# One-row mask matmuls fed by DMA, VectorE's small operations reordered, and two of them moved to GpSimd

## The chip, the cores and the metric

The kernel runs on one core of a Trainium2 chip. The metric is the device time of one execution in microseconds; lower is better. Before the change the median of three runs is 731.53 us (729.45 to 731.60).

The engines are named as the profile names them: PE is TensorE (PEld its weight loads), DVE is VectorE, ACT is ScalarE, POOL is GpSimd, SP is SyncE, which here only issues DMAs.

## The reference

The block takes 64 batches of 128 tokens with 128 features, a context of 77 rows of 96 features per batch, and a mask of 77 flags per batch.

```python
x = x + tanh(g_xattn) * xattn(layernorm(x), ctx, mask, Wq, Wk, Wv, Wo)
x = x + tanh(g_ffn)   * moe(layernorm(x), Wg, W11, W12, W2)

# xattn: 16 heads of 8 features
scores = einsum('bhid,bhjd->bhij', q, k) * hd ** -0.5
scores = where(mask[:, None, None, :], scores, -finfo.max)
out = softmax(scores) @ v, heads joined, @ Wo
# layernorm: (x - mean) / sqrt(var + 1e-5), no gain
# moe: softmax gate over 8 experts, the best 2 of each token,
#      weights divided by (their sum + 1e-8),
#      expert e: (silu(x @ W11[e]) * (x @ W12[e])) @ W2[e]
```

## The kernel before, in words

There are three stages. The attention stage works batch by batch: one batch is one tile of 128 token rows. It also routes the tokens and scatters each normalised token row twice (for its two experts) into `expert_in` in DRAM. The expert stage then runs 135 tiles of 128 scattered rows through their experts, and the closing stage adds the two weighted expert rows to each token.

The attention stage is a software pipeline over steps `s`. In step `s` each engine works on several batches at once, each at its own lag: `s.has(k)` asks if batch `s + k` exists. So step `s` computes scores and their maximum for batch `s` (lag 0), exponentials, transposes and the product with the values for batch `s - 1`, the output projection and first statistics of the second layer norm for `s - 2` and `s - 3`, the gate for `s - 5` and `s - 6`, ranks for `s - 7`, and the scatters for `s - 8`; and ahead of it, statistics of the first layer norm for `s + 4`, normalising for `s + 3`, and queries, keys and values for `s + 2`. Steps run from -4 to 71; steps 12 to 55 are a hardware loop of 4 steps a turn, the others are written out. Each engine runs its own list of instructions in the order of the code and waits for semaphores of the others; `need(engine, s, signal, step)` is a wait for what `signal` counts up to that step. Ring buffers have 2 or 4 slots (`s.par`, `s.slot`).

What the change touches:

- **The mask** (line 788). ScalarE turns the mask into `mask_b`, 0 or a huge negative number, the same on all 128 partitions (line 693). For each of 4 groups of 4 heads, a matmul with `first_b` as weights (a row of ones in partition 0, zeros elsewhere) puts the mask row into all rows of `ps_s`, repeated for 4 heads (308 columns). The score matmuls (line 793) add to it. Each of these uses only 32 rows, those of its group, and three of them make one group's score (high and low parts of queries and keys).
- **Layer norm statistics**. VectorE makes mean and variance `mv` (lines 933 to 965), then `neg_mean` (975) and `vare`, the variance plus epsilon (976). GpSimd makes `rstd = vare ** -0.5` (639) and `shift = neg_mean * rstd` (642). ScalarE normalises with them.
- **GpSimd's step**: low part of the spread keys `kbd` (329), values spread by heads `vbd` (632), `rstd`, `shift`, routing (`row8`, `prow`, token numbers in `pay`, `nextrow`; 648 to 661), and two indirect DMAs that scatter (665).
- **VectorE's step**: adds the attention output to `x_all` (912), copies gate scores and ranks `lrt` (920), sums the destination rows `dest` (930), statistics, `max`, `reciprocal` (946), normalised output `onorm` (959, for which TensorE's transposes at 816 wait), `max_index`, `pick`, the row maximum `smax` (990), its subtraction (998), and the split of keys and queries into high and low parts (1010, 1013, 329).
- **SyncE's queue**: at the start it issues loads of the weights, of all of `x` (4 MB) and of the expert weights (3 MB), then seven padding tiles (line 533); after that it has nothing to do until the expert stage.

Of the kernel before, what the change touches and what calls it, by code (L numbers as in the profile page):

```python
# [5 lines left out]
P = 128  # L6
# [8 lines left out]
HEADS = 16  # L15
# [14 lines left out]
def flamingo_block(nc, x, ctx_in, mask, g_xattn, g_ffn, wq, wk, wv, wo, wg, w11, w12, w2, out):  # L30
# [20 lines left out]
    with ExitStack() as es:  # L51
# [65 lines left out]
        first_b = sb("first_b", [P, P], BF16)  # L117
# [22 lines left out]
        neg_half = sb("neg_half", [P, 2])  # L140
        unmasked = sb("unmasked", [P, 1])
# [10 lines left out]
        dest = sb("dest", [P, 2, TOPK], U32)  # L152
# [6 lines left out]
        s_mask = sem("s_mask")  # L159
        s_ctx = [sem(f"s_ctx{i}") for i in range(UNROLL)]  # L160
# [163 lines left out]
        EARLY, VALUES, ROUTING = 5, 6, 10  # L324
# [7 lines left out]
        with ExitStack() as ps_es:  # L332
# [180 lines left out]
            @block.sync  # L513
            def _(sp):
                def load_x(k):
                    sp.dma_start(x_all[:, XC[k]:XC[k + 1], :],
                                 x[XC[k]:XC[k + 1], :, :].rearrange("b t d -> t b d")).then_inc(s_x[k], 16)

                for dst, src in ((wk_s[0:C, :], wk), (wv_s[0:C, :], wv), (wq_s[:, :], wq)):
                    sp.dma_start(dst, src).then_inc(s_w, 16)  # L520
                load_x(1)
                for dst, src in ((wo_s[:, :], wo), (wg_s[:, :], wg)):
                    sp.dma_start(dst, src).then_inc(s_wo, 16)
                for k in range(2, XN):
# [14 lines left out]
                for row in ends:  # L539
                    sp.dma_start(expert_in[bass.ds(row, P), :], padrow[:, :]).then_inc(s_tail, 16)  # L540
                sp.wait_ge(s_tail, (TILES_PAD + E) * 16)
                experts_sync(sp)

            @block.gpsimd
            def _(pool):
                pool.memset(ident[:, :], 0.0).then_inc(const_early, 1)
                pool.memset(band[:, :], 1.0).then_inc(const_early, 1)
                pool.memset(neg_half[:, :], -0.5)
                pool.wait_ge(const_early, 2)
# [10 lines left out]
                def constants_of_values():  # L560
# [3 lines left out]
                    pool.memset(first_b[:, :], 0.0).then_inc(const_pool, 1)  # L564
                    pool.wait_ge(const_pool, 3)
                    pool.memset(first_b[0:1, :], 1.0).then_inc(const_pool, 1)
# [10 lines left out]
                    pool.wait_ge(const_pool, 5)  # L577
# [38 lines left out]
                def step(s):  # L616
# [45 lines left out]
                    if s.has(-8):  # L662

                        for c in range(TOPK):
                            pool.indirect_dma_start(out=expert_in[:, :],  # L665
                                                    out_offset=bass.IndirectOffsetOnAxis(ap=dest[:, s.par(-8), c:c + 1], axis=0),
                                                    in_=pay[:, s.slot(-8), c, :], in_offset=None).then_inc(scat[s.slot(-8)], 16)
# [95 lines left out]
            def _(pe):  # L763
# [3 lines left out]
                def step(s):  # L767
# [3 lines left out]
                    if s.at(0):  # L771
                        pe.wait_ge(mask_done, 1)
# [4 lines left out]
                    if s.has(0):  # L777
# [103 lines left out]
            def _(dve):  # L881
# [12 lines left out]
                def step(s):  # L894
# [27 lines left out]
                    need(dve, s, m8_kept, -2)  # L922
                    need(dve, s, wo_taken)
                    if s.has(-8):

                        need(dve, s, prow_done, -1)
                        if s.looped or s.has(-10):
                            dve.wait_ge(scat[s.slot(-10)], (s.turn(-10) + 1) * (TOPK * 16))
                        with nc.allow_low_precision(reason="one term is not zero, a whole number below 2 ** 24"):
                            dve.tensor_reduce(out=dest[:, s.par(-8), :], in_=prow[:, s.par(-8), :, :], axis=AX_X,  # L930
# [3 lines left out]
                    if s.has(-6):  # L934

                        dve.max(out=m8[:, s.par(-6), :], in_=lrt[:, s.par(0), 0, :]).then_inc(max8_done, 1)
                    if s.has(4):

                        if not s.looped and s.n(4) in XC[1:3]:
                            dve.wait_ge(s_x[XC.index(s.n(4))], 16)  # L940
                        dve.bn_stats(out=bnst[:, s.par(0), 0, :], in_=rows(x_all, s, 4)).then_inc(bn1_done, 1)
                    if s.has(-2):

                        need(dve, s, pv_done, -1)
                        o = ps_ao[:, 0:HEADS * VW].rearrange("p (h d) -> p h d", d=VW)
                        dve.reciprocal(out=rden[:, s.par(0), :], in_=o[:, :, HD]).then_inc(rden_done, 1)
                    if s.has(-6):
                        need(dve, s, pick_done, -2)
                    if not s.has(-2):
                        if s.has(4):  # L950
                            need(dve, s, bn1_done)
                        if s.has(-3):
                            need(dve, s, bn2_done)
                        if s.has(-6):
                            need(dve, s, max8_done)
                    if s.has(-2):

                        need(dve, s, rden_done)
# [12 lines left out]
                    if s.has(4) or s.has(-3):  # L971

                        need(dve, s, mv_done)
                        k = s.slot(0)
# [180 lines left out]
```

## Time and profile before

| what | before |
|---|---|
| median of 3 runs | 731.53 us |
| lowest and highest | 729.45, 731.60 us |
| the profiled execution | 729.68 us, span 727.9 us |
| granted TensorE clock, mean | 0.937 of full speed |
| busy, share of the span | PE 86%, DVE 79%, POOL 69%, ACT 59% |
| start, 0 to 40 us | PE busy 25.6, DVE 22.6, POOL 20.5 us; DMA engines busy 88% |
| attention, 100 to 400 us | PE busy 300.0, DVE 279.9, POOL 234.7, ACT 224.1 us (of 300) |
| end of attention, 440 to 460 us | PE busy 4.0, DVE 5.1, POOL 14.4 us (of 20) |
| experts, 460 to 680 us | PE busy 202.9, POOL 170.9, DVE 154.0 us (of 220) |

The span is the time from the first to the last instruction in the trace; the time of the run is a little longer. The stages are seen in the slices of the page: loading until about 36 us, attention until about 460 us, experts until about 690 us. A matmul's end in the trace is modelled, so start to start is the surer measure of TensorE. The idle time "issue" is time for which the profile shows nothing that was waited for.

### The profile page before, as it was taken

To read this page: it belongs to the slowest core of one execution; us is meant where nothing else is said; L and a number is where in the kernel's file an instruction comes from. 1 tells how busy PE (TensorE), PEld (TensorE's weight loads), DVE (VectorE), ACT (ScalarE), POOL (GpSimd) and SP (SyncE) were. 2 spreads that over 40 slices of the span, in tenths; PEclk is the share of its full clock that TensorE was granted. 3 is DMA by queue.
4 is the path that set the end of the run, shared out by engine and by line. 5 is a ranking of instruction groups with operands and counts; after the bars stand their busy time and mean duration, and the time that the engine had idled before them with its cause. 6 is when DMAs were issued, how large, how long until landed. Compare 5 with 4: busy or idle time off the path is not lost. (4 is left out here: it accounts for less than half of the span.)

```text
span 727.9 us, 21559 instructions
## 1 busy us (share of the span) xinstructions
PE 628.5 (86%) x5915; PEld 584.8 (80%) x5916; DVE 577.1 (79%) x1889; ACT 427.2 (59%) x1052; POOL 505.8 (69%) x973
## 2 busy tenths in 40 slices
PE   3999999999999999999999982099999999999300
PEld 2799999999999999999999882099999999998300
DVE  4688999999999999999999953557787778666377
ACT  5467777777777777777777652134444444444064
POOL 5533777877777777777787766538888888878500
PEclk9999999999999999999999985589999999999755
DMA  8900111111111111111111000223333333322099
GB/s 228 293 18 18 36 38 35 37 39 39 35 35 36 35 39 39 39 35 35 33 39 35 24 19 28 63 68 90 91 87 87 87 88 89 88 81 84 28 353 339
DMA packets 60552, 54.76 MB, mean 75 GB/s; under 512 B 9262, under 2 KB 51059, under 8 KB 60513
## 3 DMA queue, kind: packets, MB, share of 16 engines
q1 hardware_dynamic: 44224, 30.18, 14.5%
q0 software_dynamic: 8416, 17.06, 7.0%
q10 hardware_dynamic: 7872, 7.06, 3.4%
q8 instruction: 18, 0.29, 0.2%
q14 instruction: 22, 0.17, 0.1%
HBM read 32.01 MB, written 22.71 MB: 75 GB/s over the span
## 5 line engine op out<-in xcount | busy, mean ns | idle before, releaser
L665 POOL DMA_INDIRECT expert_in<-pay,dest x128 | 130.2, 1018 | 53.2 <-issue 52.4
L410 POOL DMA_INDIRECT expert_out<-ye,to x135 | 137.0, 1015 | 31.1 <-POOL to L406 18.2
L447 PE MATMUL ps_s<-xeT,w1e 128*128 128x128 f32 x1080 | 145.8, 279 | 1.4 <-issue 1.1
L447 PEld LDWEIGHTS ps_s<-xeT,w1e 128*128 128x128 f32 x1080 | 132.9, 194 | 3.9 <-issue 3.2
L850 PE MATMUL ps_ao<-vbd,probT 128*128 128x54 f32 x1024 | 124.2, 276 | 0.0
L850 PEld LDWEIGHTS ps_ao<-vbd,probT 128*128 128x128 f32 x1024 | 121.3, 195 | 1.2
L426 ACT ACTIVATE sg<-ps_s 128x256 f32<-128x256 f32 x135 | 51.7, 383 | 90.3 <-PE ps_s L447 90.3
L491 DVE TENSOR_TENSOR ff<-sg,ps_s 128x256 f32<-128x256 f32 x135 | 56.9, 421 | 54.8 <-ACT sg L426 40.8
L998 DVE TENSOR_TENSOR prob<-ps_s,smax 128x1024 f32<-128x1024 f32 (+1 forms) x128 | 96.4, 794 | 2.2
L721 ACT ACTIVATE vkq<-ps_t 128x461 f32<-128x461 f32 x64 | 35.6, 557 | 103.1 <-PE ps_t L805 98.1
L990 DVE TENSOR_REDUCE smax<-ps_s 128x16 f32<-128x1232 f32 x64 | 91.5, 1430 | 2.3 <-PE ps_s L793 2.3
L715 ACT ACTIVATE prob<-prob 128x1232 f32<-128x1232 f32 x64 | 77.9, 1217 | 0.1
L505 DVE TENSOR_SCALAR w1e<-w_s 128x512 f32 x135 | 72.8, 540 | 4.9 <-PE ps_s L447 3.4
L639 POOL TENSOR_TENSOR rstd<-vare,neg_half 128x2 f32<-128x2 f32 x71 | 50.6, 713 | 29.5 <-DVE vare L976 29.2
L329 POOL TENSOR_TENSOR kbd<-kq_low,khead 128x308 fp32r<-128x308 f32 x64 | 46.5, 727 | 24.5 <-DVE kq_low L1013 23.2
L788 PE MATMUL ps_s<-mask_b,first_b 128*128 (+1 forms) x256 | 45.8, 301 | 1.6 <-ACT q_high L737 1.6
L406 POOL TENSOR_TENSOR to<-xe,no_row 128x1 uint32<-128x1 uint32 x135 | 33.1, 245 | 16.7 <-DVE ye L498 14.1
L458 PE MATMUL ps_ao<-w_s,ff 128*128 x272 | 42.3, 278 | 0.5 <-DVE ye L498 0.5
L724 ACT ACTIVATE probT<-ps_ao 128x512 f32<-128x512 f32 x64 | 37.9, 593 | 6.2 <-PE ps_ao L816 6.2
L816 PE MATMUL ps_ao<-ident,prob 128*128 128x128 f32 x256 | 39.0, 276 | 2.7 <-DVE onorm L959 2.7
L458 PE MATMUL ps_bw<-w_s,ff 128*128 x268 | 40.9, 276 | 0.0
L855 PE MATMUL ps_ao<-vbd,probT 104*128 104x72 f32 x256 | 40.5, 282 | 0.0
(152 smaller groups left out, 1586.5 us busy)
## 6 DMA issues: line engine op xcount, KB each, us to landing
xe<-expert_in SPq DMA_DIRECT2D x135, 66.0 KB
yk<-expert_out SPq DMA_DIRECT2D x32, 256.0 KB, 6.0
ctxT<-in_ctx ACTq DMA_DIRECT2D x64, 96.0 KB
out<-x_all SPq DMA_DIRECT2D x16, 256.0 KB, 5.9
expert_out<-ye,to POOLq DMA_INDIRECT x135
w_s<-in_L_ffn_W SPq DMA_DIRECT2D x2, 1024.0 KB, 11.0
expert_in<-pay,dest POOLq DMA_INDIRECT x128, 2.4
w_s<-in_L_ffn_W SPq DMA_DIRECT2D x8, 128.0 KB, 6.0
```

Of the source, the lines that this page charges most:

```text
L410: pool.indirect_dma_start(out=expert_out[:, :], out_offset=bass.IndirectOffsetOnAxis(ap=to[:, s.slot(-3), :], axis=0), in_=ye[:, s.slot(-3 ...
L426: act.activation(sg[:, s.par(0), :], ps_h[:, s.slot(0), 0:I], ACT.Silu).then_inc(silu_done, 1)
L447: last = pe.matmul(ps_h[:, s.slot(0), c * P:(c + 1) * P], w1e[:, s.slot(0), c * P:(c + 1) * P], xeT[:, s.slot(0), :], start=True, stop=True)
L458: last = pe.matmul(ps_y[s.par(0)][:, 0:D], ff[:, s.slot(-2), c * P:(c + 1) * P], w2_s[:, bass.ds(e, 1), c, :].rearrange("p a n -> p (a n)" ...
L491: dve.tensor_tensor(out=ff[:, s.slot(0), :], in0=sg[:, s.par(0), :], in1=ps_h[:, s.slot(0), I:2 * I], op=ALU.mult).then_inc(f_done, 1)
L505: dve.tensor_scalar(out=w1e[:, s.slot(2), :], in0=w1_s[:, bass.ds(e, 1), :].rearrange("p a n -> p (a n)"), scalar1=1.0, scalar2=None, op0= ...
L639: pool.tensor_tensor(out=rstd[:, k, :], in0=vare[:, k, :], in1=neg_half[:, :], op=ALU.pow).then_inc(rstd_done, 1)
L665: pool.indirect_dma_start(out=expert_in[:, :], out_offset=bass.IndirectOffsetOnAxis(ap=dest[:, s.par(-8), c:c + 1], axis=0), in_=pay[:, s. ...
L715: act.activation(prob[:, s.par(-1), :], prob[:, s.par(-1), :], ACT.Exp).then_inc(exp_done, 1)
L850: pe.matmul(ps_o[:, :, 2 * c * VW:2 * (c + 1) * VW], probT[:, c * P:(c + 1) * P], vb[:, 0, 2 * c:2 * c + 2, :].rearrange("p h d -> p (h d) ...
L990: dve.tensor_reduce(out=smax[:, s.par(0), :].rearrange("p (g h) -> p g h", g=GROUPS), in_=sc, axis=AX_X, op=ALU.max).then_inc(max_done, 1)
L998: last = dve.tensor_tensor(out=part, in0=sc[:, :, :, lo:hi], in1=top.to_broadcast([P, GROUPS, HPG, hi - lo]), op=ALU.subtract)
```

## The change

The mask: `first_b` is gone. SyncE copies, for each batch, its mask row from partitions 0, 32, 64 and 96 of `mask_b` into a ring of four slots, `mrow`, on the same four partitions; the slot is free once the scores of four steps earlier are done. Each of the four mask matmuls now has a single row as contraction: weights `ones_b[r:r+1]`, moving data `mrow[r:r+1]`, with r the first row of its group. TensorE waits for the slot's semaphore, and no longer for `mask_done`, which SyncE waits for instead. In SyncE's list the copies come after all loads and ahead of the padding.

VectorE: `reciprocal` and the statistics for lag 4 move ahead of `dest`; the waits for its own results now stand in front of `onorm`; `neg_mean` and `vare` are removed. `dest` has four slots, and waits for the scatters of lag -12 instead of -10.

GpSimd: two memsets at the start, and two `tensor_tensor` in each step, which add epsilon and multiply by -1, ahead of `rstd`.

```diff
+        mrow = sb("mrow", [P, UNROLL, M], BF16)
-        first_b = sb("first_b", [P, P], BF16)
...
             # SyncE, after the expert weights' loads
+                def step(s):
+                    if s.has(4):
+                        need(sp, s, sc_done)
+                        src = mask_b[0:P:GR, bass.ds(s.n(4), 1), :] if s.looped else mask_b[0:P:GR, s.n(4):s.n(5), :]
+                        sp.dma_start(mrow[0:P:GR, s.slot(4), :], src.rearrange("p a m -> p (a m)")).then_inc(s_mrow[s.slot(4)], 16)
+                sp.wait_ge(mask_done, 1)
+                run(sp, attend, step)
...
             # GpSimd
+                pool.memset(eps_t[:, :], LN_EPS)
+                pool.memset(minus_t[:, :], -1.0)
...
                         k = s.slot(0)
+                        need(pool, s, mv_done)
+                        pool.tensor_tensor(out=vare[:, k, :], in0=mv[:, k, :, 1], in1=eps_t[:, :], op=ALU.add).then_inc(var_done, 1)
+                        pool.tensor_tensor(out=neg_mean[:, k, :], in0=mv[:, k, :, 0], in1=minus_t[:, :], op=ALU.mult)
                         need(pool, s, var_done)
...
             # TensorE
-                        pe.wait_ge(mask_done, 1)
...
                         need(pe, s, sub_done, -1)
-                        bias = mask_b[:, bass.ds(s.n(0), 1), :] if s.looped else mask_b[:, s.n(0):s.n(1), :]
+                        pe.wait_ge(s_mrow[s.slot(0)], (s.turn(0) + 1) * 16)
 
                         for g in range(GROUPS):
-                            pe.matmul(ps_s[:, g, 0:SW], first_b[:, :], bias.to_broadcast([P, HPG, M]), start=True, stop=False)
+                            r = g * GR
+                            pe.matmul(ps_s[:, g, 0:SW], ones_b[r:r + 1, :],
+                                      mrow[r:r + 1, s.slot(0), :].unsqueeze(1).to_broadcast([1, HPG, M]), start=True, stop=False)
...
             # VectorE
                     need(dve, s, m8_kept, -2)
+                    if s.has(-2):
+
+                        need(dve, s, pv_done, -1)
+                        o = ps_ao[:, 0:HEADS * VW].rearrange("p (h d) -> p h d", d=VW)
+                        dve.reciprocal(out=rden[:, s.par(0), :], in_=o[:, :, HD]).then_inc(rden_done, 1)
+                    if s.has(4):
...
+                        dve.bn_stats(out=bnst[:, s.par(0), 0, :], in_=rows(x_all, s, 4)).then_inc(bn1_done, 1)
                     need(dve, s, wo_taken)
                     if s.has(-8):
 
                         need(dve, s, prow_done, -1)
-                        if s.looped or s.has(-10):
-                            dve.wait_ge(scat[s.slot(-10)], (s.turn(-10) + 1) * (TOPK * 16))
+                        if s.looped or s.has(-12):
+                            dve.wait_ge(scat[s.slot(-12)], (s.turn(-12) + 1) * (TOPK * 16))
...
-                        dve.tensor_scalar(out=neg_mean[:, k, :], in0=mv[:, k, :, 0], scalar1=-1.0, scalar2=None, op0=ALU.mult)
-                        dve.tensor_scalar(out=vare[:, k, :], in0=mv[:, k, :, 1], scalar1=LN_EPS, scalar2=None,
-                                          op0=ALU.add).then_inc(var_done, 1)
```

How the lists of instructions change. SyncE's list at the end of its loads, before:

```order
L526 DMA w_s<-in_L_ffn_W 128x8x256
L527 DMA w_s<-in_L_ffn_W 128x8x256
L529 DMA w_s<-in_L_ffn_W 128x2x128 x8
L533 DMA expert_in<-padrow 128x132 x7
L536 TENSOR_LOAD eint
```

and now (`w_s` are the expert weights, `mrow` the mask rows):

```order
L529 DMA w_s<-in_L_ffn_W 128x8x256
L530 DMA w_s<-in_L_ffn_W 128x8x256
L532 DMA w_s<-in_L_ffn_W 128x2x128 x8
L539 DMA mrow<-mask_b 4x77 x16
L281 UNCONDITIONAL_BRANCH
```

The mask rows of the first 16 batches stand directly behind the last weight loads, and the padding has moved behind all 64 mask rows.

GpSimd's list for one step with all lags at work, before:

```order
L329 TENSOR_TENSOR kbd<-kq_low,khead 128x308
L632 TENSOR_TENSOR vbd<-vkq,vhead 128x32x8
L639 TENSOR_TENSOR rstd<-vare,neg_half 128x2
L642 TENSOR_TENSOR shift<-neg_mean,rstd 128x2
L648 TENSOR_TENSOR row<-lrt,nextrow 128x8
L650 TENSOR_TENSOR prow<-pick,row 128x16
L657 TENSOR_TENSOR pay<-pay,turn_add 128x2
L661 TENSOR_TENSOR nextrow<-nextrow,lrt 128x8
L665 DMA expert_in<-pay,dest 67456x132 x2
```

and now:

```order
L332 TENSOR_TENSOR kbd<-kq_low,khead 128x308
L644 TENSOR_TENSOR vbd<-vkq,vhead 128x32x8
L651 TENSOR_TENSOR vare<-mv,eps_t 128x2
L652 TENSOR_TENSOR neg_mean<-mv,minus_t 128x2
L654 TENSOR_TENSOR rstd<-vare,neg_half 128x2
L657 TENSOR_TENSOR shift<-neg_mean,rstd 128x2
L663 TENSOR_TENSOR row<-lrt,nextrow 128x8
L665 TENSOR_TENSOR prow<-pick,row 128x16
L672 TENSOR_TENSOR pay<-pay,turn_add 128x2
L676 TENSOR_TENSOR nextrow<-nextrow,lrt 128x8
L680 DMA expert_in<-pay,dest 67456x132 x2
```

Two operations have come in between `vbd` and `rstd`; the rest keeps its order.

## Rows read from the trace of the kernel before

**Rows 1.** List of waits, 100 to 400 us: us in total, times, longest.
```profile
POOL expert_in L665 <- issue: 37.6, 94, 0.5
POOL rstd L639 <- DVE vare L976: 8.9, 47, 0.2
DVE x_all L912 <- PE ps_bw L874: 6.7, 26, 0.4
```

**Rows 2.** Timeline of TensorE, one step: start us, us, engine, instruction.
```profile
205.16 0.69 PE L788 MATMUL ps_s<-mask_b,first_b 128*128 x4
205.78 0.56 PE L793 MATMUL ps_s<-kbd,q_high 32*128 32x308 f32 x8
206.41 0.49 PE L802 MATMUL ps_t<-wv_s,ctxT 96*128 96x128 f32 x2
...
211.52 0.71 PE L788 MATMUL ps_s<-mask_b,first_b 128*128 x4
```

**Rows 3.** Timeline of GpSimd, one step and the `vbd` two steps on.
```profile
206.96 0.64 POOL L632 TENSOR_TENSOR vbd<-vkq,vhead 128x256 f32<-128x256 f32 x1
207.79 0.72 POOL L639 TENSOR_TENSOR rstd<-vare,neg_half 128x2 f32<-128x2 f32 x1 [0.18 <-DVE vare L976]
208.59 0.19 POOL L642 TENSOR_TENSOR shift<-neg_mean,rstd 128x2 f32<-128x2 f32 x1
208.74 0.20 POOL L648 TENSOR_TENSOR row<-lrt,nextrow 128x8 f32<-128x8 f32 x1
...
209.31 0.19 POOL L657 TENSOR_TENSOR pay<-pay,turn_add 128x2 uint32<-128x2 uint32 x1
209.65 0.20 POOL L661 TENSOR_TENSOR nextrow<-nextrow,lrt 128x8 f32<-128x8 f32 x1
...
219.75 0.63 POOL L632 TENSOR_TENSOR vbd<-vkq,vhead 128x256 f32<-128x256 f32 x1
```

**Rows 4.** Timeline of TensorE from the start.
```profile
18.37 1.19 PE L788 MATMUL ps_s<-mask_b,first_b 128*128 128x308 bf16 x4 [0.76 <-ACT q_high L737]
...
24.63 1.19 PE L788 MATMUL ps_s<-mask_b,first_b 128*128 128x308 bf16 x4 [0.87 <-ACT q_high L737]
25.74 0.89 PE L793 MATMUL ps_s<-kbd,q_high 32*128 32x308 f32 x8
...
39.51 0.71 PE L788 MATMUL ps_s<-mask_b,first_b 128*128 128x308 bf16 x4
...
51.76 0.69 PE L788 MATMUL ps_s<-mask_b,first_b 128*128 128x308 bf16 x4
```

**Rows 5.** Timeline of SyncE's DMA issues.
```profile
22.30 8.15 SPq L529 DMA_DIRECT2D w_s<-in_L_ffn_W  x8
30.50 4.86 SPq L533 DMA_DIRECT2D expert_in<-padrow  x7
```

**Rows 6.** DMA issues from 0 to 8 and 28 to 31 us: KB, median us to landing.
```profile
wk_s<-in_L_xattn_Wk SPq DMA_DIRECT2D x1, 48.0 KB, 2.2
...
w_s<-in_L_ffn_W SPq DMA_DIRECT2D x3, 128.0 KB, 5.0
expert_in<-padrow SPq DMA_DIRECT2D x1, 66.0 KB, 4.0
```

**Rows 7.** Timeline of VectorE and GpSimd in step 4, ahead of the scatters.
```profile
51.08 0.47 DVE L329 TENSOR_TENSOR kbd<-kq_high,khead 128x308 fp32r<-128x308 f32 x1
51.96 0.35 DVE L912 SCALAR_TENSOR_TENSOR x_all<-ps_bw,gains,x_all 128x128 f32<-128x128 f32 x1 [0.41 <-PE ps_bw L867]
...
51.31 0.80 POOL L329 TENSOR_TENSOR kbd<-kq_low,khead 128x308 fp32r<-128x308 f32 x1 [2.57 <-DVE kq_low L1013]
```

**Rows 8.** Timeline from 404 us, and the list of waits from 415 to 490 us.
```profile
404.54 0.71 POOL L329 TENSOR_TENSOR kbd<-kq_low,khead 128x308 fp32r<-128x308 f32 x1
...
405.20 0.64 POOL L632 TENSOR_TENSOR vbd<-vkq,vhead 128x256 f32<-128x256 f32 x1
...
405.28 0.60 DVE L976 TENSOR_SCALAR vare<-mv 128x2 f32<-128x2 f32 x1
...
POOL rstd L639 <- DVE vare L976: 3.8, 3, 2.1
```

More of the change, by code:

```diff
@@ L140, in flamingo_block @@
         neg_half = sb("neg_half", [P, 2])
+        eps_t = sb("eps_t", [P, 2])
+        minus_t = sb("minus_t", [P, 2])
         unmasked = sb("unmasked", [P, 1])
@@ L151, in flamingo_block @@
         prow = sb("prow", [P, 2, TOPK, E])
-        dest = sb("dest", [P, 2, TOPK], U32)
+        dest = sb("dest", [P, UNROLL, TOPK], U32)
         ustri = sb("ustri", [P, P], BF16)
@@ L159, in flamingo_block @@
         s_mask = sem("s_mask")
+        s_mrow = [sem(f"s_mrow{i}") for i in range(UNROLL)]
         s_ctx = [sem(f"s_ctx{i}") for i in range(UNROLL)]
@@ L323, in flamingo_block @@
         XN = len(XC) - 1
-        EARLY, VALUES, ROUTING = 5, 6, 10
+        EARLY, VALUES, ROUTING = 5, 4, 8
         def spread_keys(eng, s, lag, part):
@@ L576, in constants_of_values @@
                                        base=0, pattern=[[0, NC_B], [-KB, HPC]], channel_multiplier=1).then_inc(const_pool, 1)
-                    pool.wait_ge(const_pool, 5)
+                    pool.wait_ge(const_pool, 3)
                     pool.affine_select(out=w, in_=w, compare_op=ALU.is_ge, fill=0.0,
@@ L665, in step @@
                             pool.indirect_dma_start(out=expert_in[:, :],
-                                                    out_offset=bass.IndirectOffsetOnAxis(ap=dest[:, s.par(-8), c:c + 1], axis=0),
+                                                    out_offset=bass.IndirectOffsetOnAxis(ap=dest[:, s.slot(-8), c:c + 1], axis=0),
                                                     in_=pay[:, s.slot(-8), c, :], in_offset=None).then_inc(scat[s.slot(-8)], 16)
@@ L922, in step @@
                     need(dve, s, m8_kept, -2)
+                    if s.has(-2):
[3 more added lines that the diff above has]
+                    if s.has(4):
+                        if not s.looped and s.n(4) in XC[1:3]:
+                            dve.wait_ge(s_x[XC.index(s.n(4))], 16)
+                        dve.bn_stats(out=bnst[:, s.par(0), 0, :], in_=rows(x_all, s, 4)).then_inc(bn1_done, 1)
                     need(dve, s, wo_taken)
@@ L926, in step @@
                         need(dve, s, prow_done, -1)
-                        if s.looped or s.has(-10):
-                            dve.wait_ge(scat[s.slot(-10)], (s.turn(-10) + 1) * (TOPK * 16))
+                        if s.looped or s.has(-12):
+                            dve.wait_ge(scat[s.slot(-12)], (s.turn(-12) + 1) * (TOPK * 16))
                         with nc.allow_low_precision(reason="one term is not zero, a whole number below 2 ** 24"):
-                            dve.tensor_reduce(out=dest[:, s.par(-8), :], in_=prow[:, s.par(-8), :, :], axis=AX_X,
+                            dve.tensor_reduce(out=dest[:, s.slot(-8), :], in_=prow[:, s.par(-8), :, :], axis=AX_X,
                                               op=ALU.add).then_inc(dest_done, 1)
@@ L936, in step @@
                         dve.max(out=m8[:, s.par(-6), :], in_=lrt[:, s.par(0), 0, :]).then_inc(max8_done, 1)
+                    if s.has(-2):
+                        need(dve, s, rden_done)
                     if s.has(4):
[L939 to L946, printed above, removed]
+                        need(dve, s, bn1_done)
+                    if s.has(-3):
+                        need(dve, s, bn2_done)
                     if s.has(-6):
                         need(dve, s, pick_done, -2)
[L949 to L955, printed above, removed]
+                        need(dve, s, max8_done)
                     if s.has(-2):
-                        need(dve, s, rden_done)
                         dve.tensor_tensor(out=onorm[:, s.par(-2), :, :], in0=o[:, :, 0:HD],
@@ L970, in step @@
                         dve.max_index(out=ix8[:, s.par(-6), :], in_max=m8[:, s.par(-6), :], in_values=lrt[:, s.par(0), 0, :]).then_inc(ix8_done, 1)
-                    if s.has(4) or s.has(-3):
-                        need(dve, s, mv_done)
-                        k = s.slot(0)
-                        dve.tensor_scalar(out=neg_mean[:, k, :], in0=mv[:, k, :, 0], scalar1=-1.0, scalar2=None, op0=ALU.mult)
-                        dve.tensor_scalar(out=vare[:, k, :], in0=mv[:, k, :, 1], scalar1=LN_EPS, scalar2=None,
-                                          op0=ALU.add).then_inc(var_done, 1)
                     if s.has(-6):
```

4 lines of the change are left out of this document (1 added, 3 removed).

## The prediction

> **What bounds the kernel now.** I read the page's shares first, then the chain of waits, then the long middle stage step by step. The chain that ended last covers only the closing stage, so it says nothing about this change. The engine shares in the attention stage are all high, and the list of waits between 100 and 400 us holds almost nothing [rows 1]: GpSimd's two scatters sit behind an idle of 37.6 us in 94 cases (0.40 each) that the profile puts down to nothing, GpSimd's `rstd` waits 8.9 us in 47 steps for VectorE's `vare` (0.19 a step), and VectorE's first operation waits 6.7 us in 26 cases for TensorE. So three engines run nearly level and their steps must be laid out one by one.
>
> TensorE: one step goes from 205.16 to 211.52, 6.36 us, with no gap [rows 2]. The four mask matmuls L788 hold the queue for 0.62 us (to 205.78); the twelve score matmuls L793 on 32-row strips need 0.63 us together (205.78 to 206.41), that is 0.21 per four.
>
> GpSimd: from one `vbd` to the one two steps on is 219.75 - 206.96 = 12.79, so 6.395 us a step [rows 3]. In this step it idles only between the end of `vbd` (207.60) and `rstd` (207.79). The idle before each scatter has one length every time, so I count it as work. GpSimd's own floor is then 6.395 less the part of that gap that is a wait. A following operation that waits for nothing starts 0.15 after the one before (`shift` 208.59, `row` 208.74), some 0.05 before its end; so `rstd` could start at 207.55 in place of 207.79, and the floor is 6.395 - 0.24 = 6.155. The busy share of GpSimd, 69% on the page, hides this.
>
> So TensorE sets the pace, and GpSimd is 0.24 a step behind it.
>
> **The mask rows by DMA: the start.** The first score matmuls run at 18.37 [rows 4]. In the changed kernel they wait for the first mask row. SyncE issues these rows only behind its eight `w2` loads, and its queue is held up: the `w2` issues run from 22.30 to 30.45, and only then comes what follows, at 30.50 [rows 5]. That next DMA, the padding, landed 4.0 us after issue, and the loads just ahead of it 5.0 [rows 6]. A mask row is tiny (four rows of 154 bytes) but stands in the same queue behind the same loads, so I give it the padding's 4.0: it lands at 34.5. Its bounds are 2.2 (what `wk_s` took on an empty queue [rows 6], giving 32.7) and 5.0 (35.5). TensorE works in order, so nothing behind that matmul can go ahead. Cost: 34.5 - 18.37 = 16.1 us (14.3 to 17.1). Nothing hides it; what the first mask matmuls waited for before (mask conversion, constants) and the two more memsets of GpSimd lie far ahead of 34.5.
>
> The Trainium skill (DMA: Bandwidth & Descriptors, "Why a DMA increments its semaphore by 16 and not by 1") says that only the DMA engines which a transfer uses post its completion. By that rule a four-row transfer would wait for the backlog of few engines and could come nearer to the lower bound, and the sum would be up to 1.8 us lower; no row here shows a four-row transfer on this queue.
>
> **The mask matmuls.** Four matmuls of one row each, on four strips, instead of four over 128 rows. Nearest row: four score matmuls on four strips take 0.21. Saving 0.62 - 0.21 = 0.41 a step (bounds 0, if they do not run side by side, and 0.62). Where it counts: in the first two steps matmuls are slower (L788 to L793 is 25.74 - 24.63 = 1.11 [rows 4]), so 0.41 x 1.11 / 0.62 = 0.73 each, and 0.4 in the third: 1.9 us. In steps 3 to 7, before the scatters, the pace is (51.76 - 39.51) / 2 = 6.13 [rows 4], GpSimd is idle for long (2.57 us before `kbd` [rows 7]), and VectorE waits 0.41 for TensorE at 51.96 [rows 7]: these five steps get the whole cut, 5 x 0.41 = 2.1 us. From step 8 on it counts only if GpSimd lets it.
>
> **VectorE's order.** `reciprocal` and the first statistics move ahead of `dest`; they fill pauses of about 0.1. Two operations go. VectorE is waiting for TensorE in about half of the steps already [rows 1], so this opens slack and is worth nothing by itself: 0. If it all counted, it would only keep VectorE from becoming the bound when TensorE gets shorter. The scatter wait moved from lag 10 to lag 12 ends no wait in the list [rows 1]: 0.
>
> **Two more operations on GpSimd.** `vare` and `neg_mean` now stand between `vbd` and `rstd`. Their input `mv` is ready before `vbd` ends, so the wait of 0.24 goes and their time comes. `vare` could start at 207.55, `neg_mean` 0.15 later, `rstd` 0.15 after that (207.85), by when `vare` has been done for 0.1. That is 0.30 for 0.24: +0.06 a step. Lower bound 0 (they cost what the wait cost); upper bound, each like `pay` to `nextrow`, 209.65 - 209.31 = 0.34 with waits in between: 0.68 - 0.24 = +0.44. A second thing comes on top: VectorE, freed of its wait, moves ahead of GpSimd, and its two-operand work meets GpSimd's. Where that happens now, GpSimd's `kbd` takes 0.80 beside VectorE's `kbd` [rows 7], and 0.71 where it runs alone, as at 404.54 [rows 8]. So +0.09. I take 0.15 a step. Queued behind the new pair are `rstd`, `shift` (for ScalarE's normalising), the routing operations and both scatters; all start that much later. From step 8 to 64 that is 57 x 0.15 = 8.6 us (0 to 25).
>
> The Trainium skill (Perfetto Trace Analysis, "Optimizing Scalar/DVE Operations") warns that GpSimd and VectorE share a port into SBUF, so that moving work between these two might not help. By that rule, the trace agrees: VectorE's `vare` at 405.28 takes 0.60, not 0.16, and ends at 405.88, just after GpSimd's `vbd` (405.20 + 0.64) [rows 8].
>
> **The drain.** Between 415 and 490 us GpSimd waits three times, 3.8 us together, for `vare` [rows 8], as the last steps are short of work. With GpSimd the late one, it finds its inputs ready there. I take 3.0 of the 3.8 back (0 to 3.8). The expert and closing stages are untouched.
>
> **Sum.** Against the profiled execution's own 729.7 us (span 727.9 and 1.8 around it): + 16.1 - 1.9 - 2.1 + 8.6 - 3.0 = +17.7, so 747.4. That execution is 1.85 below the median of the runs shown; as the runs reach from 729.45 to 731.6, I add about half of that: 748.
>
> **The rivals.**
> 1. GpSimd's pair is dear: each costs 0.34, at the upper bound, 57 x 0.44 = 25 instead of 8.6: 764. For it: new waits on its own results; against it: already ended waits cost nothing at `row`.
> 2. Cheap pair and early row: landing at 32.7, no loss in the steps, the whole 3.8 in the drain: 729.7 + 14.3 - 1.9 - 2.1 - 3.8 = 736, or 737 on the median's scale. For it: the pair fits the old wait; against it: all three ends at once.
> 3. The other side, faster: GpSimd isn't near its limit. If the 0.40 before each scatter is slack and not work, the pace from step 8 is TensorE's, 0.41 shorter: 729.7 + 16.1 - 1.9 - 2.1 - 57 x 0.41 = 718, or 719 on the median's scale. For it: between 100 and 400 us TensorE is busy 100%, GpSimd 78% (the table above). Against it: this idle never changes its length. It decides once the step falls under 6.395 - 12.1 / 57 = 6.18 us.
> 4. The one-row matmuls don't run side by side (the change doesn't do what it says): no 1.9 and no 2.1, the rest as in the forecast: 752.
>
> **How the numbers follow.** Forecast 0.57, rival 1 0.16, rival 2 0.11, rival 3 0.08, rival 4 0.08. Everything but rival 3 is slower. A measurement of this kernel tells about 0.3% (2.2 us) from no change; between rival 3 and 737 some 0.02 falls there. So faster 0.08, same 0.02, slower 0.90. The range goes from above rival 2 (739) to below rival 1 (761).
>
> **What would show it.** Right: the first score group starts near 34.5 with the mask row's landing ahead of it, and TensorE idle until then; L788's successor to L793 takes some 0.2; GpSimd's step is 6.45 to 6.6 with no wait before `vare`, and TensorE shows gaps of about 0.5 a step. Wrong: a first score group near 18, a GpSimd step under 6.4, or GpSimd operations between `vbd` and `rstd` over 0.5 long.

## The result, and the profile after

The changed kernel takes 749.26 us (median of 4 runs, 747.91 to 750.73) against 731.39 us for the kernel before on the same chip. The ratio is 1.026, with a 95% interval of 1.024 to 1.028: 2.6% slower, some 18 us. The forecast was 748 us with a range of 739 to 761.

The profiled execution of the changed kernel is its slowest (750.73 us, span 749.0), so its span is 21.1 us above that of before, which is one of its kernel's fastest (729.68 us). From corresponding operations in the two traces this divides as follows. The marks are GpSimd's `vbd` in step 9, the first step with the scatters in full swing, the one in step 62, which is the last, and the first load of scattered rows by SyncE.

| stretch | before | after | difference |
|---|---|---|---|
| start to `vbd` of step 9 | 79.20 | 90.74 | +11.5 |
| the next 53 steps | 338.72 (6.391 each) | 349.41 (6.593 each) | +10.7 |
| drain, to the first load of the expert stage | 53.68 | 51.54 | -2.1 |
| expert and closing stage, to the end of the span | 256.3 | 257.3 | +1.0 |

**The start.** These are TensorE's and SyncE's timelines of the changed kernel, start us, us, engine, instruction, with the idle time ahead and its releaser in brackets. They answer to [rows 4, 5].

```profile
34.62 0.45 PE L803 MATMUL ps_s<-mrow,ones_b 1*128 1x308 bf16 x4 [16.57 <-DMA mrow<-mask_b]
34.64 0.94 PE L809 MATMUL ps_s<-kbd,q_high 32*128 32x308 f32 x8
...
39.94 0.45 PE L803 MATMUL ps_s<-mrow,ones_b 1*128 1x308 bf16 x4 [0.98 <-DVE kbd L332]
...
48.17 0.31 PE L803 MATMUL ps_s<-mrow,ones_b 1*128 1x308 bf16 x4
```

```profile
22.70 7.86 SPq L532 DMA_DIRECT2D w_s<-in_L_ffn_W  x8
30.60 11.11 SPq L539 DMA_DIRECT2D mrow<-mask_b  x6
```

The first mask row is issued at 30.60, behind the weight loads, and TensorE stands still for 16.57 us until it has landed. The first scores start at 34.62 in place of 18.37.

**The steady steps.** The list of waits of the changed kernel, 100 to 400 us (us in total, times, longest), answers to [rows 1]. The first line here is of the kernel before: it heads its list, and [rows 1] do not show it.

```profile
ACT vkq L721 <- PE ps_t L805: 66.5, 44, 1.7
```

```profile
ACT xn L719 <- POOL shift L657: 41.8, 43, 1.2
...
DVE x_all L928 <- PE ps_bw L890: 21.1, 42, 0.8
PE ps_ao L832 <- ACT prob L730: 20.5, 39, 0.8
```

Before, ScalarE waited 1.5 us a step for TensorE, and the others hardly at all. Now everybody waits but GpSimd (the list does put 5.5 us of its idle before scatters to ScalarE, but in pieces of the same 0.3 that it has before every second scatter): ScalarE for GpSimd's `shift`, about 1 us a step, TensorE for ScalarE behind that, and VectorE for TensorE. A chain like this is read from its far end, and at that end stands the engine that waits for nothing. GpSimd's timeline for one step (and the `vbd` of the next one), answering to [rows 3], with VectorE's in the same stretch below it:

```profile
208.98 0.63 POOL L644 TENSOR_TENSOR vbd<-vkq,vhead 128x256 f32<-128x256 f32 x1
209.57 0.22 POOL L651 TENSOR_TENSOR vare<-mv,eps_t 128x2 f32<-128x2 f32 x1
209.76 0.19 POOL L652 TENSOR_TENSOR neg_mean<-mv,minus_t 128x2 f32<-128x2 f32 x1
209.91 0.84 POOL L654 TENSOR_TENSOR rstd<-vare,neg_half 128x2 f32<-128x2 f32 x1
...
215.61 0.63 POOL L644 TENSOR_TENSOR vbd<-vkq,vhead 128x256 f32<-128x256 f32 x1
...
209.78 0.39 DVE L1020 TENSOR_TENSOR kq_low<-vkq,kq_high 128x205 fp32r<-128x205 f32 x1
210.10 0.47 DVE L332 TENSOR_TENSOR kbd<-kq_high,khead 128x308 fp32r<-128x308 f32 x1
```

The new pair sits back to back, and `rstd` starts 0.93 after `vbd` does; before it was 0.83. It also takes 0.84 and not 0.72, while VectorE works on `kq_low` and `kbd`. The step is 6.63 long; this is the form of three steps in four, and the fourth takes about 6.53.

**The mask matmuls.** TensorE's timeline, one step, answering to [rows 2]:

```profile
210.84 0.31 PE L803 MATMUL ps_s<-mrow,ones_b 1*128 1x308 bf16 x4
210.88 0.55 PE L809 MATMUL ps_s<-kbd,q_high 32*128 32x308 f32 x8
211.27 0.30 PE L809 MATMUL ps_s<-kbd,kq_low 32*128 32x308 f32 x4
211.50 0.49 PE L818 MATMUL ps_t<-wv_s,ctxT 96*128 96x128 f32 x2
```

The four mask matmuls hold the queue for 0.04 us in place of 0.62; the twelve score matmuls still need 0.62. They cost next to nothing: by their modelled ends, 0.31 after their start, they run beside the score matmuls too.

### The profile page after: what moved, and what is told of

Read it like the earlier page. It is cut to its first block and busy times, and to the rows that moved or that the text cites. A ratio compares the mean times of both kernels' runs of the same rounds, so it can differ in the third digit from the quotient of the medians.

```text
span 749.0 us, 21835 instructions
## 1 busy us (share of the span) xinstructions
PE 604.5 (81%) x5915; PEld 572.9 (76%) x5916; DVE 550.8 (74%) x1747; ACT 433.8 (58%) x1052; POOL 532.4 (71%) x1115
## 5 line engine op out<-in xcount | busy, mean ns | idle before, releaser
L413 POOL DMA_INDIRECT expert_out<-ye,to x135 | 139.6, 1034 | 30.5 <-POOL to L409 18.8
L866 PE MATMUL ps_ao<-vbd,probT 128*128 128x54 f32 x1024 | 122.1, 273 | 0.0
L508 DVE TENSOR_SCALAR w1e<-w_s 128x512 f32 x135 | 62.5, 463 | 5.1 <-PE ps_s L450 3.4
L832 PE MATMUL ps_ao<-ident,prob 128*128 128x128 f32 x256 | 42.2, 288 | 29.5 <-ACT prob L730 27.8
L832 PEld LDWEIGHTS ps_ao<-ident,prob 128*128 128x128 f32 x256 | 27.6, 143 | 39.8 <-ACT prob L730 28.1
L736 ACT ACTIVATE vkq<-ps_t 128x461 f32<-128x461 f32 x64 | 34.6, 540 | 40.4 <-PE ps_t L821 40.3
L719 ACT ACTIVATE xn<-x_all,shift,rstd 128x128 f32 (+1 forms) x64 | 31.6, 494 | 44.8 <-POOL shift L657 44.3
L654 POOL TENSOR_TENSOR rstd<-vare,neg_half 128x2 f32<-128x2 f32 x71 | 54.8, 772 | 0.0
L928 DVE SCALAR_TENSOR_TENSOR x_all<-ps_bw,gains,x_all 128x128 f32 (+1 forms) x64 | 22.5, 351 | 36.9 <-PE ps_bw L890 34.3
L760 ACT ACTIVATE pay<-xn 128x256 f32<-128x256 f32 x64 | 26.9, 421 | 34.9 <-DMA expert_in<-pay,dest 34.9
L409 POOL TENSOR_TENSOR to<-xe,no_row 128x1 uint32<-128x1 uint32 x135 | 30.8, 228 | 17.9 <-DVE ye L501 14.9
```

The costliest lines, as they stand in the source:

```text
L413: pool.indirect_dma_start(out=expert_out[:, :], out_offset=bass.IndirectOffsetOnAxis(ap=to[:, s.slot(-3), :], axis=0), in_=ye[:, s.slot(-3 ...
L508: dve.tensor_scalar(out=w1e[:, s.slot(2), :], in0=w1_s[:, bass.ds(e, 1), :].rearrange("p a n -> p (a n)"), scalar1=1.0, scalar2=None, op0= ...
L832: last = pe.transpose(dst[:, (c % 4) * P:(c % 4 + 1) * P], pr[:, c * P:(c + 1) * P], ident[:, :])
L866: pe.matmul(ps_o[:, :, 2 * c * VW:2 * (c + 1) * VW], probT[:, c * P:(c + 1) * P], vb[:, 0, 2 * c:2 * c + 2, :].rearrange("p h d -> p (h d) ...
```

## The experiments

Each kernel ran in three rounds beside the kernel before; ratios are to that kernel, with their 95% intervals. "Pace" is the mean time from one `vbd` of GpSimd to the next over the 53 steps of the table above, in the profiled execution.

**1. The mask part alone** (label only_mask). The kernel before, with these lines and their set-up:

```diff
+                        sp.dma_start(mrow[0:P:GR, s.slot(4), :], ...).then_inc(s_mrow[s.slot(4)], 16)
...
-                            pe.matmul(ps_s[:, g, 0:SW], first_b[:, :], bias.to_broadcast([P, HPG, M]), start=True, stop=False)
+                            r = g * GR
+                            pe.matmul(ps_s[:, g, 0:SW], ones_b[r:r + 1, :],
+                                      mrow[r:r + 1, s.slot(0), :].unsqueeze(1).to_broadcast([1, HPG, M]), start=True, stop=False)
```

> The kernel before with the mask part alone (mask rows by DMA in SyncE's queue, one-row matmuls); VectorE's order and its two operations for variance and negative mean as before. Theory (the late first row costs 14 us at step 3, and GpSimd's own step of 6.16 us is the bound once TensorE is shorter): the start is as in the changed kernel, first scores near 34.6; from step 8 the pace falls from 6.39 to 6.15 to 6.25, 55 x 0.2 = 11 us back, so about 731 to 735. Rival 1 (VectorE's two small operations stay stuck behind GpSimd's values operation, so the wait of 0.2 remains): pace 6.39, 743. Rival 2 (the idle before a scatter is slack, and GpSimd is no bound): pace 6.0 or less, 722.

Measured: 744.9 us, ratio 1.020 (1.017 to 1.023). The pace is 6.383, as before, though TensorE has lost 0.58 us of work a step. The theory, which gave the steps 0.2 back, is refuted, and rival 1 holds. GpSimd's and VectorE's timelines of this kernel show why:

```profile
205.76 0.63 POOL L644 TENSOR_TENSOR vbd<-vkq,vhead 128x256 f32<-128x256 f32 x1
...
205.81 0.62 DVE L988 TENSOR_SCALAR neg_mean<-mv 128x2 f32<-128x2 f32 x1
206.35 0.15 DVE L989 TENSOR_SCALAR vare<-mv 128x2 f32<-128x2 f32 x1
...
206.58 0.72 POOL L651 TENSOR_TENSOR rstd<-vare,neg_half 128x2 f32<-128x2 f32 x1 [0.18 <-DVE vare L989]
```

VectorE's `neg_mean`, 0.16 us of work where nothing holds it, starts just after `vbd` and ends with it, 0.62 later. So `vare` ends 0.1 after `vbd` does, and `rstd` starts 0.2 after it, in all 47 steps between 100 and 400 us. A shorter TensorE step alone doesn't remove that wait. VectorE is in it as well as GpSimd: it waits for nobody in this stretch and is busy for 287.8 of 300 us, the 0.4 or so of standing still in each step included. The two engines hold each other at 6.383; how much VectorE's own list adds to that, this run can't tell. Experiments 6 and 7 get the pair out of the way of `vbd`.

**2. The two operations on GpSimd alone** (label only_pool).

```diff
-                        dve.tensor_scalar(out=neg_mean[:, k, :], in0=mv[:, k, :, 0], scalar1=-1.0, scalar2=None, op0=ALU.mult)
-                        dve.tensor_scalar(out=vare[:, k, :], in0=mv[:, k, :, 1], scalar1=LN_EPS, scalar2=None,
-                                          op0=ALU.add).then_inc(var_done, 1)
+                        pool.tensor_tensor(out=vare[:, k, :], in0=mv[:, k, :, 1], in1=eps_t[:, :], op=ALU.add).then_inc(var_done, 1)
+                        pool.tensor_tensor(out=neg_mean[:, k, :], in0=mv[:, k, :, 0], in1=minus_t[:, :], op=ALU.mult)
```

> The kernel before with only the two small operations moved to GpSimd. Theory (GpSimd becomes the bound by its own instructions): start unchanged, pace from step 8 at 6.45 to 6.6 in place of 6.39, so 55 x 0.06 to 0.2 = +3 to +11 us: 735 to 742. Rival (the slower pace of the changed kernel comes from VectorE meeting GpSimd because TensorE is shorter, not from the two operations): pace 6.4, 731 to 733.

Measured: 734.88 us, ratio 1.005 (1.003 to 1.007), just under the expected range. The pace is 6.510, in the slowest of ten executions. In the first ten steps of the stretch it is 6.455, that is 0.06 above before, and 6.52 later.

**3. VectorE's order alone** (label only_order).

```diff
+                        dve.reciprocal(out=rden[:, s.par(0), :], in_=o[:, :, HD]).then_inc(rden_done, 1)
...
+                        dve.bn_stats(out=bnst[:, s.par(0), 0, :], in_=rows(x_all, s, 4)).then_inc(bn1_done, 1)
                     need(dve, s, wo_taken)
...
-                        if s.looped or s.has(-10):
+                        if s.looped or s.has(-12):
```

> The kernel before with only VectorE's new order, four slots for the destinations and the scatter wait at lag 12. Theory (VectorE has slack, TensorE is the bound): no change, 731 within 1.5 us. Rival (the order shortens the way from TensorE's last matmul to the normalised output, on which the pace hangs): 55 x 0.1 to 0.2 less, 720 to 726.

Measured: 729.47 us, ratio 0.997 (0.994 to 0.999). The pace is 6.396, unchanged. With the long mask matmuls the step doesn't hang on this order. The median lies 1.8 us lower, just outside the 1.5 expected, and 0.8 of it is there by step 9.

**4. The first four mask rows early** (label row_early). The changed kernel, with the rows for batches 0 to 3 issued by ScalarE:

```diff
-                    if s.has(4):
+                    if s.looped or s.has(4) and s.n(4) >= 4:   # SyncE
...
+                    if not s.looped and -2 <= s.n(0) <= 1:      # ScalarE
+                        r = s.n(2)
+                        act.dma_start(mrow[0:P:GR, r, :], mask_b[0:P:GR, r:r + 1, :].rearrange("p a m -> p (a m)")).then_inc(s_mrow[r], 16)
```

> The changed kernel, but the first four mask rows are issued by ScalarE, one a step from step -2 on, right behind the mask conversion; SyncE issues the rest. Theory (the late first row is the whole loss of the start): first scores back near 19, everything else as in the changed kernel, so 749.3 less 14 to 16: 733 to 736. Rival (the loads keep the DMA engines so busy that a row on the other queue lands late too, 5 us or more after issue): first scores at 20 to 25, 738 to 742.

Measured: 737.0 us, ratio 1.009 (1.006 to 1.012). TensorE's timeline:

```profile
19.31 0.45 PE L807 MATMUL ps_s<-mrow,ones_b 1*128 1x308 bf16 x4 [0.87 <-ACT q_high L756]
```

The first scores no longer wait for a mask row. It was issued at 12.17, so it landed within 7.1 us; how much sooner, the trace doesn't show. Step 9 is reached at 74.81 in place of 90.74, 15.9 us earlier, and the pace is the same 6.598. The median falls by 12.3 us and not by the 14 to 16 expected: in the profiled pair 15.7 are still there at the last `vbd`, 14.0 at the first load of the expert stage and 13.6 at the end. So the late row costs 16 us at its place. What follows gives 2 of it back in this pair, by what mechanism is open; the rest of the difference to 12.3 is that the changed kernel's profiled execution lies 1.5 above its median.

**5. The same rows by SyncE, ahead of the expert weights** (label row_mid). The changed kernel, with these lines; the later list starts at row 4:

```diff
+                sp.wait_ge(mask_done, 1)
+                for r in range(UNROLL):
+                    sp.dma_start(mrow[0:P:GR, r, :], mask_b[0:P:GR, r:r + 1, :].rearrange("p a m -> p (a m)")).then_inc(s_mrow[r], 16)
                 sp.dma_start(w1_s[:, :, 0:I], w11.rearrange("e h i -> h e i")).then_inc(s_wffn, 16)
```

> The changed kernel, but SyncE issues the first four mask rows ahead of the expert weights' loads, behind the loads of x, at about 16.4 us. Theory (a small transfer lands only when what stands in front of it in its queue has landed): the x load issued last before it took 12 us to land, so the first rows land at 25 to 28 and the first scores start then, 7 to 9 us earlier than at 34.6: 740 to 743. Rival (only the issue was late, a row itself lands in 4 us or less whatever stands ahead): first scores at 20.5 or earlier, 735.

Measured: 741.47 us, ratio 1.015 (1.011 to 1.019). SyncE's and TensorE's timelines:

```profile
16.73 5.03 SPq L531 DMA_DIRECT2D mrow<-mask_b  x4
...
24.66 0.45 PE L806 MATMUL ps_s<-mrow,ones_b 1*128 1x308 bf16 x4 [6.70 <-DMA mrow<-mask_b]
```

From its issue to the matmul that needs it a transfer of 0.6 KB takes 7.9 us here, from 16.73 to 24.66, behind the large loads of `x`, and 4.0 us behind the weight loads in the changed kernel (30.60 to 34.62). In these two places its time went with what stood in front of it, and not with its size. It came a little before the 25 expected, and far behind the rival's 20.5.

**6. The pair back on VectorE** (label early_dve). row_early with the two lines of experiment 2 undone.

> row_early with the two small operations back on VectorE (at their old place behind max_index). GpSimd's cycle with the old wait for vare was 6.386 us with the long mask matmuls (before) and with the short ones (only_mask). Theory (GpSimd is the bound, and the wait belongs to its cycle, as VectorE's operation can't start before GpSimd's values operation ends): pace 6.39 from step 8; against row_early (6.60) 50 x 0.2 = 10 to 11 less, 726 to 728, that is 4 under the kernel before from the shorter start. Rival (TensorE and VectorE, running ahead, stretch the cycle): pace 6.5, 732.

Measured: 719.5 us, ratio 0.986 (0.982 to 0.989): faster than both theories said. The pace is 6.290, not 6.39. GpSimd's and VectorE's timelines, two steps:

```profile
207.51 0.19 DVE L990 TENSOR_SCALAR neg_mean<-mv 128x2 f32<-128x2 f32 x1
207.61 0.15 DVE L991 TENSOR_SCALAR vare<-mv 128x2 f32<-128x2 f32 x1
207.68 0.60 DVE L998 TENSOR_TENSOR pick<-iota_e,ix 128x16 bf16<-128x16 f32 x1
...
207.62 0.63 POOL L644 TENSOR_TENSOR vbd<-vkq,vhead 128x256 f32<-128x256 f32 x1
208.21 0.72 POOL L651 TENSOR_TENSOR rstd<-vare,neg_half 128x2 f32<-128x2 f32 x1
...
220.10 0.63 POOL L644 TENSOR_TENSOR vbd<-vkq,vhead 128x256 f32<-128x256 f32 x1
220.24 0.52 DVE L990 TENSOR_SCALAR neg_mean<-mv 128x2 f32<-128x2 f32 x1
220.91 0.72 POOL L651 TENSOR_TENSOR rstd<-vare,neg_half 128x2 f32<-128x2 f32 x1 [0.18 <-DVE vare L991]
```

In the first of these steps both of VectorE's operations have started before `vbd` does at 207.62, `vare` by 0.01 us, and neither is held; `rstd` follows `vbd` without a wait, and the step is 6.16 long. It is `pick` that now stands still for 0.60, and nobody needs it at once. That is one step in four. In the others `vbd` still catches `vare` or `neg_mean`, as in the second step shown, and `rstd` starts 0.75 to 0.82 after `vbd` in place of 0.59. Against only_mask the steady steps differ only in VectorE's order and the four slots of `dest` that go with it. This order was worth nothing while TensorE was level with GpSimd (experiment 3), and is worth 0.09 a step, 5 us, once it is not.

**7. The pair on ScalarE** (label early_act). Ahead of ScalarE's copy of `vkq`, with the pair gone from GpSimd:

```diff
+                        act.activation(vare[:, k, :], mv[:, k, :, 1], ACT.Identity, bias=eps_t[:, 0:1], scale=1.0)
+                        act.activation(neg_mean[:, k, :], mv[:, k, :, 0], ACT.Copy, scale=-1.0).then_inc(var_done, 1)
```

> row_early with the two small operations on ScalarE, ahead of its copy of values, keys and queries, where it idles. Theory (GpSimd's floor is its own instructions, 6.155 us, once it neither waits for vare nor does the pair): pace 6.16 to 6.25 from step 8, 50 x 0.35 to 0.44 less than row_early: 715 to 720. Rival 1 (the wait of 0.2 stays, as ScalarE's result also comes late): 6.39, 727. Rival 2 (ScalarE becomes the bound by 0.4 us more work a step): 6.5 and more, over 730.

Measured: 717.81 us, ratio 0.984 (0.981 to 0.987), the lowest of all, though its interval overlaps with that of early_dve. GpSimd's timeline:

```profile
206.34 0.62 POOL L644 TENSOR_TENSOR vbd<-vkq,vhead 128x256 f32<-128x256 f32 x1
206.93 0.72 POOL L651 TENSOR_TENSOR rstd<-vare,neg_half 128x2 f32<-128x2 f32 x1
...
212.50 0.63 POOL L644 TENSOR_TENSOR vbd<-vkq,vhead 128x256 f32<-128x256 f32 x1
```

This step is 6.16 us, GpSimd's bare list of instructions. The mean pace is 6.234, as two steps in four are longer by about 0.2: there ScalarE's pair comes later, and `rstd` with it.

**8. The pair twice** (label pair_twice).

```diff
+                        pool.tensor_tensor(out=spare[:, 0:2], in0=mv[:, k, :, 1], in1=eps_t[:, :], op=ALU.add)
+                        pool.tensor_tensor(out=spare[:, 2:4], in0=mv[:, k, :, 0], in1=minus_t[:, :], op=ALU.mult)
```

> row_early with the pair of small operations on GpSimd done a second time, into a spare tile (extra work that nothing reads). Theory (every instruction added to GpSimd's step is on the path, 0.15 each from start to start): pace 6.60 + 0.30 = 6.90, 737 + 55 x 0.30 = 753 to 754. Rival (the slow pace comes from a round trip GpSimd - ScalarE - TensorE and not from GpSimd's own list, with slack of 0.2 or more in GpSimd's step): less than half of it, 737 to 745.

Measured: 767.25 us, ratio 1.051 (1.045 to 1.056). The added work is on the path, and the rival falls, but the size was missed: the pace is 7.153, that is 0.56 above row_early and not 0.30. Groups of GpSimd's instructions between 200 and 300 us (busy us, mean ns of one, idle before), and one meeting with VectorE:

```profile
L655 POOL TENSOR_TENSOR spare<-mv,minus_t 128x2 f32<-128x2 f32 x14 | 5.7, 409 | 0.0
L654 POOL TENSOR_TENSOR spare<-mv,eps_t 128x2 f32<-128x2 f32 x14 | 4.2, 302 | 0.0
L652 POOL TENSOR_TENSOR vare<-mv,eps_t 128x2 f32<-128x2 f32 x14 | 3.2, 226 | 0.0
...
204.67 0.47 DVE L333 TENSOR_TENSOR kbd<-kq_high,khead 128x308 fp32r<-128x308 f32 x1
...
204.76 0.42 POOL L655 TENSOR_TENSOR spare<-mv,minus_t 128x2 f32<-128x2 f32 x1
205.15 0.72 POOL L657 TENSOR_TENSOR rstd<-vare,neg_half 128x2 f32<-128x2 f32 x1
```

Three operations of one shape take 0.23, 0.30 and 0.41 on average, by their place in the step. Where such an operation meets VectorE's key splitting it is stretched: here the second `spare` ends with VectorE's `kbd`, and `rstd`, now behind both, is back at 0.72. The two spare ones take 0.33 more than twice 0.19, `rstd` 0.10 less than in the changed kernel, which with the expected 0.30 makes most of the 0.56. The granted clock dipped to 0.91 or 0.92 in a few stretches of 20 us here, and GpSimd's steps were no longer in them.

**9. The kernel before with the pair on ScalarE** (label act_stats_long_mask). The diff of experiment 7 on the kernel before, without the mask part and VectorE's new order.

> The kernel before (mask matmuls over 128 rows, old order of VectorE) with the two small operations on ScalarE. Theory (before the change TensorE, 6.37, and GpSimd with its wait, 6.39, were level, so freeing GpSimd alone frees nothing): pace 6.36 to 6.38, 729 to 731. Rival (TensorE's step had hidden slack and GpSimd alone set the pace): pace 6.2, 720.

Measured: 731.22 us, ratio 1.002 (1.001 to 1.004). The pace is 6.399. TensorE's step is the bound here: it waits for nobody between 100 and 400 us and is busy all of it. GpSimd still waits, 8.3 us in 34 cases, now for ScalarE's `neg_mean`; a shorter wait there would bring nothing.

**10. One more operation off GpSimd** (label token_dve). row_early, with the token addition on VectorE:

```diff
-                        pool.tensor_tensor(out=tok, in0=tok, in1=turn_add[:, :], op=ALU.add).then_inc(tok_done, 1)
...
+                        dve.tensor_tensor(out=tok, in0=tok, in1=turn_add[:, :], op=ALU.add).then_inc(tok_done, 1)
```

> row_early with the addition to the token numbers (pay, 0.34 us from its start to the next operation's) moved from GpSimd to VectorE, behind dest. Theory (GpSimd's list is the bound): pace 6.60 less 0.3 to 0.4, 737 - 55 x 0.34 = 718 to 721. Rival (the round trip or the shared port sets it): less than 0.15 a step, 729 and more.

Measured: 726.76 us, ratio 0.994 (0.992 to 0.996). The pace is 6.441, 0.16 below row_early and not 0.34, so half of the gain came, and neither side was right in size. The list of waits tells where the rest went, 100 to 400 us:

```profile
POOL vare L651 <- DVE mv L983: 19.7, 47, 0.5
```

GpSimd waits for VectorE in every step, 0.4 us each, and VectorE, which waits for no other engine, has become the bound.

**11. The same on early_act** (label token_dve_act).

> early_act with the same move of the token addition to VectorE. Theory: GpSimd's floor falls to 5.83, and TensorE's own step, 6.37 less 0.58 for the short mask matmuls, is 5.79; VectorE's own step with 0.1 more is 5.9 to 6.0 and becomes the bound: pace 5.9 to 6.0, 717.8 - 53 x 0.25 = 703 to 707. Rival (VectorE meets GpSimd more often and each waits for the other): pace 6.1 and more, 712 and more.

Measured: 734.21 us, ratio 1.003 (1.001 to 1.004). This missed badly: by the ratios 1.9% slower than early_act, some 14 us, with a pace of 6.560. Its list of waits from 100 to 400 us and VectorE's and GpSimd's timelines:

```profile
POOL rstd L651 <- ACT neg_mean L734: 37.9, 45, 0.9
...
207.31 0.48 DVE L963 CUSTOM_DVE_ANT_0 pay<-pay,turn_add 128x4 uint16<-128x4 uint16 x1
...
211.30 1.06 POOL L675 DMA_INDIRECT expert_in<-pay,dest  x1 [0.36 <-issue]
...
211.87 0.55 DVE L1023 TENSOR_SCALAR kq_high<-vkq 128x205 uint32<-128x205 uint32 x1
```

On VectorE the unsigned addition is an operation of 0.48 us, not of 0.17 as its other small ones, and it stands ahead of `onorm` and `mv`. On top, `kq_high`, 0.26 in early_act, takes 0.55 and ends at 212.42, 0.06 after the scatter's record does (211.30 + 1.06). GpSimd idles 0.8 a step for ScalarE, which waits for VectorE's `mv`: by this list the round trip VectorE, ScalarE, GpSimd is now the bound. No run took it apart.

## Why the prediction was right, and where it was not

**The late first row.** Its step came out as written: issue at 30.60 (30.5 was forecast), landing and first scores at 34.6 (34.5), 16.25 us of delay (16.1). The row took the padding's 4.0 us; that it has only four partitions brought it in no sooner. row_early takes it away and row_mid moves it with its place in the queue, so the cause is shown.

**The mask matmuls.** They were mis-sized: 0.58 is saved each step, not 0.41. The four were taken at the price of four score matmuls, but one-row matmuls also run beside the score matmuls behind them. In the steps before the scatters the step got shorter by 0.5 of these 0.58: the three behind the score matmuls at 48.17 take 5.64 each, where it was 6.13. By step 9 the profile is 11.5 us behind, so 16.25 - 11.5 = 4.7 us were won back, where 1.9 + 2.1 = 4.0 were written: the miss is worth 0.7 us. With the scatters at work the shorter matmuls gained nothing while the pair stayed as it was, by only_mask, as forecast.

**What bounds the kernel.** TensorE as pacemaker, level with GpSimd: right, by act_stats_long_mask, where the pair is out of `vbd`'s way, nothing is gained and TensorE has no gap. GpSimd's floor of 6.155: right, 6.16 in early_act. That TensorE led is also what the largest wait of the kernel before says, ScalarE's 66.5 us for TensorE; the prediction passed it over when it called the list almost empty. But the prediction read GpSimd's wait of 0.19 for `vare` as slack, "0.24 a step behind". It is none that a faster TensorE can use: only_mask keeps the wait and its pace of 6.383 with TensorE 0.58 shorter. In the kernel before, TensorE and GpSimd with its wait were at their limits at once, and the busy shares showed one of them at 86% and the other at 69%.

**VectorE's order.** Costed at nothing: right for the changed kernel, where GpSimd is the bound, and to within 0.3% alone. Between only_mask and early_dve it is worth 5 us. The prediction did say that it opens slack; it did not see that this slack lets VectorE's pair start ahead of GpSimd's `vbd` in one step of four, and earlier than it did in the others.

**The pair on GpSimd.** The term was 0.15 a step and 8.6 us; measured are 0.20 and 10.7. This is the term that was mis-sized most. Its first part, 0.30 for 0.24, is exact: only_pool's first steps show +0.06, and steps 11 to 14 of the changed kernel take 6.46. The second part, VectorE ahead of GpSimd and meeting it, was forecast with 0.09 and is 0.14: in the changed kernel the pace goes from 6.46 to 6.60 (from step 18 on), when VectorE's lead has grown until its splitting of keys falls on `rstd`. In those first steps `kq_low` starts 2.5 us after `vbd`, later 0.8, and then `rstd` is 0.12 and `vare` 0.04 longer in three steps of four. GpSimd's `kbd`, whose 0.80 the 0.09 was read from, still takes 0.71: the kind of meeting was right, and its place was not. `rstd`'s mean is 0.82 between 200 and 300 us. This is read from the traces (the overlap above) and from pair_twice; no run took away VectorE's side of it.

**The drain** gave 2.1 us back where 3.0 were written. GpSimd's three waits for `vare` are gone there, all 3.8 us; but the new pair stands in four steps behind the last `vbd` too, at 0.30 each, and that cost was left out of the term. The stages behind it, put at nothing, are 1.0 longer in this execution, within what the runs of one kernel differ by.

**The sum.** In the two profiled executions the terms add up to +21.1 us, where the forecast had +17.7. The medians differ by only 17.9, since the execution profiled before lies 1.7 us below its median and the one after 1.5 above. So that 749.26 comes so close to 748 is in part luck: the terms can be told to some 3 us together, no better.

**The rivals.** Rival 3, GpSimd not at its limit, falls: its idle before the scatters is the same 0.49 and 0.30 in the changed kernel and in early_act, where the step stops at 6.16 without a wait, and a doubled pair costs more than its bare time. Rival 4 falls with the 0.04. Rival 1 falls too: it had the pair at 0.34 each for waits on its own results, and the two start 0.19 and 0.15 before what follows them. That a pair can be that dear pair_twice does show, 0.56 for the second one, but by meeting VectorE.

**A better version.** The mask part is good if its first rows don't stand behind the weight loads, and the pair should be on neither GpSimd nor late on VectorE. early_act, 717.81 us, is 1.6% faster than the kernel before and, by the ratios, 4% faster than the changed one.

## What to carry to other kernels

In these runs a DMA appended to a queue cost what was queued ahead of it, small as it was, so the first turn of a steady little transfer belongs ahead of the bulk loads or on another queue. When several engines are level, lay out one step of each by start times, count an idle of constant length as work until a run shows otherwise, and ask of every short wait if it ends by the waiter's own doing: then it is part of that engine's cycle. Work goes to an engine that waits in every step (here ScalarE, 1.5 us before `vkq`). Busy shares don't find it: between 100 and 400 us in the kernel before GpSimd, which had no room, is busy for 234.7 us and ScalarE, which had, for 224.1.

## What the runs showed of the hardware that I had not expected

- One-row matmuls on four strips, followed by 32-row matmuls on the same strips, held TensorE's queue for 0.04 us together; twelve score matmuls of 308 columns took 0.62 as before.
- A 128x2 `TENSOR_SCALAR` on VectorE took 0.15 alone and up to 0.62 when GpSimd's `vbd` had just begun; it ended with it (only_mask). A 128x2 operation on GpSimd took 0.19 alone and 0.41 on average where it met VectorE's `kbd` (pair_twice).
- An unsigned 32-bit addition of two numbers a row ran on VectorE as a custom operation with a median of 0.42 us in token_dve and 0.47 in token_dve_act; on GpSimd it took 0.19.
